# Fourth norm and second mixture in one block, with eight units' gate and up products ahead of the routing

### What does this kernel compute?

```python
x = x + attn_b(layernorm(x))        # its output projection is part of the block of the fourth norm
xn = layernorm(x)                   # fourth norm
scores = sigmoid(xn @ gate_w.T) + gate_bias                 # 64 experts
group_scores = scores.reshape(T, 8, 8).max(axis=-1)
_, sel_groups = lax.top_k(group_scores, 4)                  # 4 groups of 8
masked_scores = scores * mask(sel_groups)
topk_w, topk_i = lax.top_k(masked_scores, 6)                # 6 experts
comb[token, topk_i] = topk_w / (topk_w.sum() + 1e-8)        # routing weights
h = silu(xn @ eg_w) * (xn @ eu_w)                           # all experts, inner size 64
out = x + shared_expert(xn) + einsum(h, ed_w, comb)
```

### What was edited?

The blocks of the fourth norm and of the second mixture become one block, `second_mixture`. In it TensorE goes on to the gate and up products of units 0 to 7 right behind the logits, with three banks that each hold a gate and an up product. While the routing runs on VectorE, ScalarE makes the SiLU and also copies the up products out of PSUM, and GpSimd multiplies the two. From unit 8 on VectorE does it as before. Down products of units 1 and later start behind unit 9 and come two for each unit until they are three units behind; the routing weights are turned after unit 7 instead of after unit 2. The sigmoid's table is loaded ahead of the norm by a two-column activation. The semaphores of the first mixture are cleared in the third norm. In the routing, which the first mixture uses too, one 4-dimensional product masks the groups instead of eight small ones, one subtraction replaces a comparison and a product, and the scale of 16 moves into a fused operation.

```diff
-                    norm_phase(nc, phase("norm3", norm, "norm1"), x_own, KT, w, xnT, bank)
+                    norm_phase(nc, phase("norm3", norm, "norm1"), x_own, KT, w, xnT, bank, over=[phases["moe1"]])
-            xh, xl = (lb(s, [P, OWN * P], F16) for s in ("xh2", "xl2"))
-            score = lb("score2", [P, OWN, E], F32)
             with ExitStack() as scope:
-                xnT = scope.enter_context(nc.sbuf_tensor("xnT_4", [P, OWN * P], F32))
-                norm_phase(nc, phase("norm4", scope), x_own, OWN, w, xnT, bank, halves=(xh, xl, score),
-                           attention=(attn_tok, w["b_wo"]), over=[phases["moe1"]])
-            with ExitStack() as scope:
-                moe_phase(nc, phase("moe2", scope, "moe1"), w, x_own, OWN, xh, xl, score, wh, wl, bank, out)
+                second_mixture(nc, phase("moe2", scope, "moe1"), w, x_own, attn_tok, wh, wl, bank, out)
@@ -1726,31 +1720,29 @@
-        for g in range(GROUPS):
-            e = E // GROUPS
-            last = vector.tensor_tensor(masked[:, :, g * e:(g + 1) * e], score[:, :, g * e:(g + 1) * e],
-                                        chosen[:, :, g:g + 1].broadcast_to([P, tiles, e]), ALU.mult)
-        link(last)
+        by_group = dict(g=GROUPS, e=E // GROUPS)
+        link(vector.tensor_tensor(masked[:, :, 0:E].rearrange("p t (g e) -> p t g e", **by_group),
+                                  score[:, :, :].rearrange("p t (g e) -> p t g e", **by_group),
+                                  chosen[:, :, :].rearrange("p t (g o) -> p t g o", o=1)
+                                  .broadcast_to([P, tiles, GROUPS, E // GROUPS]), ALU.mult))
-            last = vector.match_replace(left[:, t, :], top[:, 1, t, :], masked[:, t, :], -self.BIG)
-        link(vector.tensor_tensor(score[:, :, :], left[:, :, 0:E], masked[:, :, 0:E], ALU.not_equal))
-        yield
-        link(vector.tensor_tensor(score[:, :, :], score[:, :, :], masked[:, :, 0:E], ALU.mult))
+        link(vector.tensor_tensor(score[:, :, :], masked[:, :, 0:E], left[:, :, 0:E], ALU.subtract))
-        link(vector.tensor_scalar(total[:, 1, :], total[:, 0, :], HS, None, ALU.mult))
         yield
-        link(vector.tensor_tensor(score[:, :, :], score[:, :, :],
-                                  total[:, 1, :].rearrange("p (t o) -> p t o", o=1).broadcast_to([P, tiles, E]), ALU.mult))
+        link(vector.scalar_tensor_tensor(
+            out=score[:, :, :], in0=score[:, :, :], scalar=HS,
+            in1=total[:, 0, :].rearrange("p (t o) -> p t o", o=1).broadcast_to([P, tiles, E]), op0=ALU.mult, op1=ALU.mult))
...
+    AHEAD, PAIR_BANKS, TAKEN, GATED, RING, LAG = 8, 3, 4, 12, 6, 3
+    act_g = ph.sb("act_g", [P, TAKEN, width], F32)
+    up_taken = ph.sb("up_taken", [P, TAKEN, width], F32)
+    gated = ph.sb("gated", [P, GATED, width], F32)
+    hidden = ph.sb("hidden", [P, RING, width], F32)
+    hh = ph.sb("hh", [P, RING, width], F16)
+    hl = ph.sb("hl", [P, RING, width], F16)
...
+    FIRST_DOWN_AT = 6
+    def downs_by(u):
+        return min(u - LAG, 2 * (u - AHEAD))
+    def highs_by(u):
+        return min(u - 1, 2 * (u - AHEAD + 1) + (u >= AHEAD + 4))
+    def weighted_by(u):
+        return {AHEAD: 6, AHEAD + 1: 8, AHEAD + 2: 8}.get(u, u)
+    PICK_AT = {1: AHEAD + 1, 2: AHEAD + 3}
+    picks_at = {PICK_AT.get(n, QUARTERS * n + 1): n for n in range(1, PAIRS // QUARTERS)}
...
+            def product(dst, p, m, high, low, first, last):
+                cols = slice(m * P, (m + 1) * P)
+                return split_product(nc, dst, wh[:, p, cols], wl[:, p, cols], high, low, first, last)
+            def gate_and_up(u):
+                if u >= PAIR_BANKS + AHEAD:
+                    pe.wait_ge(gated_done, u - PAIR_BANKS - AHEAD + 1)
+                elif u >= PAIR_BANKS:
+                    pe.wait_ge(raised, u - PAIR_BANKS + 1)
+                product(gate_bank(u), order[u], 0, xh[:, :], xl[:, :], True, True)
+                product(up_bank(u), order[u], 1, xh[:, :], xl[:, :], True, True).then_inc(pair_ps, 1)
+            def down(u):
+                pe.wait_ge(low_done, u + 1)
+                product(ACC, order[u], 2, hh[:, u % RING, :], hl[:, u % RING, :], u == 0, u == NU - 1)\
+                    .then_inc(down_done, 1)
+            def pick_four(n):
+                if n:
+                    pe.wait_ge(hidden_done, QUARTERS * n)
+                pe.wait_ge(comb_ready, 1)
+                for u in range(QUARTERS * n + 1, QUARTERS * (n + 1) + 1):
+                    q, a = divmod(order[u], AQ)
+                    rows = slice(q * QROWS, (q + 1) * QROWS)
+                    last = nc.tensor.matmul(weight_bank(u), w["pick"][rows, a, :], comb[rows, :], start=True, stop=True)
+                last.then_inc(weight_ps, 1)
...
+            pe.wait_ge(high_ready, 1)
+            pe.wait_ge(low_ready, 1)
+            for u in range(AHEAD):
+                gate_and_up(u)
+                if u == FIRST_DOWN_AT:
+                    down(0)
+            pe.wait_ge(weights_ready, 1)
+            for t in range(tiles):
+                last = nc.tensor.transpose(turned_weights[:, t * P:(t + 1) * P],
+                                           halves[:, t].rearrange("p q m e -> p (q m e)"), w["ident_h"][:, :])
+            last.then_inc(comb_ps, 1)
+            for u in range(AHEAD, NU):
+                gate_and_up(u)
+                if u == AHEAD:
+                    pick_four(0)
+                for d in range(max(1, downs_by(u - 1) + 1), downs_by(u) + 1):
+                    down(d)
+                if u in picks_at:
+                    pick_four(picks_at[u])
+            for d in range(downs_by(NU - 1) + 1, NU):
+                down(d)
...
+            def high(u):
+                if u:
+                    act.wait_ge(hidden_done, u)
+                else:
+                    act.wait_ge(ahead_done, 1)
+                if u >= RING:
+                    act.wait_ge(down_done, u - RING + 1)
+                nc.scalar.activation(hh[:, u % RING, :], hidden[:, u % RING, :], ACT.Copy).then_inc(high_done, 1)
+            def silu(u):
+                act.wait_ge(pair_ps, u + 1)
+                if u >= TAKEN + AHEAD:
+                    act.wait_ge(gated_done, u - TAKEN - AHEAD + 1)
+                elif u >= TAKEN:
+                    act.wait_ge(ahead_done, u - TAKEN + 1)
+                nc.scalar.activation(act_g[:, u % TAKEN, :], gate_bank(u), ACT.Silu, scale=1.0 / (XS * WS))\
+                    .then_inc(silu_done, 1)
...
+            act.wait_ge(attn_turned, 1)
+            nc.scalar.activation(attnT[:, :], ATTN, ACT.Copy).then_inc(attn_ready, 1)
+            nc.scalar.activation(warm[:, :], ident[:, 0:2], ACT.Sigmoid)
+            act.wait_ge(xn_turned, 1)
+            nc.scalar.activation(xnT[:, :], NORMED, ACT.Copy).then_inc(xnT_ready, 1)
+            nc.scalar.activation(xh[:, :], NORMED, ACT.Copy, scale=XS).then_inc(high_ready, 1)
+            act.wait_ge(logits_ps, 1)
+            nc.scalar.activation(score[:, :, :].rearrange("p t e -> p (t e)"), LOGIT[:, 0:tiles * E], ACT.Sigmoid)\
+                .then_inc(score_ready, 1)
+            for u in range(AHEAD):
+                silu(u)
+                nc.scalar.activation(up_taken[:, u % TAKEN, :], up_bank(u), ACT.Copy,
+                                     scale=(1.0 if u else HS) / (XS * WS)).then_inc(raised, 1)
+                if u == 3:
+                    high(0)
+            act.wait_ge(comb_ps, 1)
+            nc.scalar.activation(comb[:, :], turned_weights, ACT.Copy).then_inc(comb_ready, 1)
+            for u in range(AHEAD, NU):
+                silu(u)
+                for h in range(max(1, highs_by(u - 1) + 1), highs_by(u) + 1):
+                    high(h)
+            for h in range(highs_by(NU - 1) + 1, NU):
+                high(h)
+            act.wait_ge(down_done, NU)
+            nc.scalar.activation(yT[:, :], ACC, ACT.Copy, scale=1.0 / (HS * WS)).then_inc(y_ready, 1)
...
+            def gate(u):
+                dve.wait_ge(pair_ps, u + 1)
+                dve.wait_ge(silu_done, u + 1)
+                nc.vector.scalar_tensor_tensor(out=gated[:, u % GATED, :], in0=up_bank(u), scalar=1.0 / (XS * WS),
+                                               in1=act_g[:, u % TAKEN, :], op0=ALU.mult, op1=ALU.mult)\
+                    .then_inc(gated_done, 1)
+            def weighted(u):
+                if u < AHEAD:
+                    dve.wait_ge(ahead_done, u + 1)
+                else:
+                    dve.wait_ge(gated_done, u - AHEAD + 1)
+                dve.wait_ge(weight_ps, group_of(u) + 1)
+                if u >= RING:
+                    dve.wait_ge(low_done, u - RING + 1)
+                nc.vector.tensor_tensor(hidden[:, u % RING, :], weight_bank(u), gated[:, u % GATED, :], ALU.mult)\
+                    .then_inc(hidden_done, 1)
...
+            dve.wait_ge(score_ready, 1)
+            for _ in routing.steps(dve, score, halves):
+                pass
```

(148 more changed lines are left out.)

### Where does the old version spend its time?

The page is one execution under the profiler, slowest core; times in us unless marked ns, Lnnn a source line. Parts: engine busy times, 40 slices in busy tenths (PEclk is TensorE's granted clock), DMA queues, the critical chain, the costliest instruction groups (busy, mean ns, idle before and its releaser), DMA issues. The chain is left out here.

```text
span 497.2 us, 7969 instructions; the slowest of 8 cores (493.9 to 497.2 us)
## 1 busy us (share of the span) xinstructions
PE 416.1 (84%) x2617; PEld 192.6 (39%) x2617; DVE 357.8 (72%) x964; ACT 308.9 (62%) x562; POOL 186.7 (38%) x218
## 2 busy tenths in 40 slices
PE   2957998999997779899999999845568878956996
PEld 1322343233333234344444444323324434533774
DVE  2799999898976657698677876457679777027775
ACT  4856985498986654755555755425426775844674
POOL 7214366032622225445555555533301011201564
PEclk9976999799999999999999999958567999985999
DMA  5144231203100072000000000000100000000000
GB/s 136 39 108 102 74 82 33 64 18 79 50 1 0 2 190 71 1 2 0 1 0 3 1 1 0 0 2 1 42 0 1 2 0 1 2 1 2 0 3 13
DMA packets 11706, 14.02 MB, mean 28 GB/s; under 512 B 2544, under 2 KB 10224, under 8 KB 11472
## 3 DMA queue, kind: packets, MB, share of 16 engines
q1 hardware_dynamic: 11664, 13.50, 10.7%
HBM read 11.75 MB, written 0.13 MB: 24 GB/s over the span
## 5 line engine op out<-in xcount | busy, mean ns | idle before, releaser
L2218 POOL TENSOR_TENSOR hl_moe<-hidden_moe,hh_moe 128x512 f16<-128x512 f32 (+1 forms) x99 | 98.5, 995 | 90.9 <-ACT hh_moe L1998 90.8
L2020 ACT ACTIVATE act_g_moe<-ps 128x512 f32<-128x512 f32 (+1 forms) x99 | 52.1, 526 | 67.3 <-PE ps L1675 65.4
L1172 ACT ACTIVATE prob_attention<-ps 128x512 f32<-128x512 f32 x144 | 75.0, 605 | 23.7 <-PE ps L1120 23.4
L2153 DVE SCALAR_TENSOR_TENSOR gated_moe<-ps,act_g_moe 128x512 f32<-128x512 f32 (+1 forms) x96 | 57.7, 601 | 34.3 <-PE ps L1675 25.4
L1095 PE MATMUL ps<-k_stack,q_stack 128*128 128x512 f16 (+1 forms) x192 | 55.4, 361 | 9.7 <-DVE half_max_attention L1265 5.0
L2161 DVE TENSOR_TENSOR hidden_moe<-ps,gated_moe 128x512 f32<-128x512 f32 (+1 forms) x96 | 57.8, 602 | 7.3 <-PE ps L1927 4.1
L1998 ACT ACTIVATE hh_moe<-hidden_moe 128x512 f16<-128x512 f32 (+1 forms) x99 | 54.8, 553 | 6.4 <-DVE hidden_moe L2161 4.6
L1265 DVE CUSTOM_DVE_ANT_0 junk_attention<-ps,w_causal 128x512 bf16<-128x512 f32 (+3 forms) x128 | 54.8, 484 | 4.7 <-PE ps L1095 4.3
L1673 PE MATMUL ps<-x_halves,wh 128*128 128x512 f16 x132 | 50.3, 381 | 4.9 <-ACT act_g_moe L2020 2.9
L1120 PE MATMUL ps<-q_stack,k_stack 128*128 128x512 f16 (+2 forms) x192 | 50.4, 339 | 1.4 <-ACT prob_attention L1172 1.0
L1674 PE MATMUL ps<-x_halves,wl 128*128 128x512 f16 x132 | 50.0, 379 | 0.0
(11 more groups left out here) (253 smaller groups left out, 698.8 us busy)
## 6 DMA issues: line engine op xcount, KB each, us to landing
raw_weights_attention<-in_experts SPq DMA_DIRECT2D x33, 192.0 KB, 2.7
q_stack<-q_flat SPq DMA_DIRECT2D x16, 64.0 KB, 2.0
w_k_decay<-in_k_decay SPq DMA_DIRECT2D x1, 960.0 KB, 11.5
w_b_wu<-in_b_wu SPq DMA_DIRECT2D x1, 864.0 KB, 8.2
x_tok<-in_x SPq DMA_DIRECT2D x2, 256.0 KB, 3.2
q_stack<-max_neg_attention SPq DMA_DIRECT2D x32, 1.0 KB
w_b_wq<-in_b_wq SPq DMA_DIRECT2D x1, 512.0 KB, 5.9
q_stack<-q_flat SPq DMA_DIRECT2D x2, 256.0 KB, 4.0
```

What stands on the lines that cost most here:

```text
L1172: nc.scalar.activation(prob[:, n % PROBS, i, 0:width], bank(S_BANKS + t % ST_BANKS)[:, 0:width], ACT.Exp, scale=scale).then_inc(exp_done, 1)
L2020: nc.scalar.activation(act_g[:, u % RING, :], bank(GATE)[:, 0:width], ACT.Silu, scale=1.0 / (XS * WS)).then_inc(silu_done, 1)
L2153: nc.vector.scalar_tensor_tensor(out=gated[:, u % RING, :], in0=bank(UP + u % UPS)[:, 0:width], scalar=1.0 / (XS * WS), in1=act_g[:, u % R ...
L2218: nc.gpsimd.tensor_tensor(hl[:, u % RING, :], hidden[:, u % RING, :], hh[:, u % RING, :], ALU.subtract)\
```

### How fast was the old version?

| | before |
|---|---|
| time, median of 3 runs | 498.99 us |
| the profiled execution: time, span of its slowest core | 498.99 us, 497.2 us |
| span over the cores | 493.9 to 497.2 us |
| TensorE busy | 416.1 us (84%) |
| VectorE busy | 357.8 us (72%) |
| ScalarE busy | 308.9 us (62%) |
| GpSimd busy | 186.7 us (38%) |
| TensorE first works in the block of the fourth norm | at 441.37 us |
| TensorE's first product of the second mixture | at 449.16 us |

### What did the forecast say?

TensorE was taken to set the pace once the last mixture is under way, with waits before that. Savings of 5.1 us less 1.7 us of new costs gave 3.4 us, so 495.6 us, 494.0 to 497.6 in 8 of 10 cases.

### What happened to the run time?

The kernel needs nearly the same time, 0.3% less.

The changed kernel took 497.32 us (median of 10 runs, 496.45 to 498.18) against 499.02 us before: a ratio of 0.997, 95% interval 0.9961 to 0.9979, so 1.7 us (1.0 to 1.9) less. The forecast was 3.4 us less. In two later sets the same kernel was slower than the kernel before (1.0035 and 1.0038); in the profiled execution of the first of them four cores were granted a TensorE clock of only 0.81 in the last mixture. The reading here is of a trace in which all eight cores had 1.00 there (its execution took 498.04 us, the span of its slowest core is 496.3 us).

The account below looks back on a forecast made before the run.

Parts of the forecast that it names:

- work per unit stays the same afterwards, and so does the tail: Second mixture after the downs catch up, to the kernel's end: no change in time per unit or in the tail.
- the sum of the stands: TensorE's waits in the last block: 2.33 and about 1 us go, about 1 and 0.7 us come.
- the clock: Start of the last mixture: unbroken products should let TensorE's clock rise sooner, counted at only 0.5 us saved.
- The 2.33 us for the routing weights: TensorE's idle before the routing weights in the last mixture: goes, since eight units of work cover the routing.
- about 1 us behind it: Time between the turn of the routing weights and the next product: about 1 us saved.
- 1 us for the first down product: Behind unit 6, TensorE idles about 1 us while the first down waits for five GpSimd products and one low half.
- 0.7 us for catching up: While downs run two per unit, GpSimd needs 1.3 us for two low halves, as much as TensorE: 0.7 us lost.
- the 0.64 us forecast: Units 0 to 7: each of the eight products GpSimd now makes takes about 0.64 us.
- The earlier start: Step from block to block goes: first products start near 447.9 instead of 449.16 us, 1.3 us saved.
- The shorter routing lies off the path: Routing in the last mixture: shortening it saves nothing itself, as unit 7 should end after the routing does.
- The other side: GpSimd products stretch routing past unit 7, TensorE returns to half clock: 5 us more, near 500.5 us; slower 0.08.

### Why the prediction missed

**The main cause.** The change was 1.7 us faster where 3.4 us was forecast, because TensorE stood for other engines where the forecast had it working. Read from the traces of both kernels, the block from TensorE's first transpose of the attention output to its last transposes went from 52.69 to 51.31 us on the slowest core, 1.38 us. What it gained came from an earlier start (1.2 us) and less time at half clock (some 2.5 us); what it lost came from two steps that failed. One is "work per unit stays the same afterwards, and so does the tail", put at nothing: it cost 1.21 us. The other is the sum of the stands, forecast to shrink by 1.6 us (2.33 and 1 us go, 1 and 0.7 us come): they grew by about 1.1 us. A third error went the other way: the clock gave 2.5 us instead of 0.5. So it is luck that 497.3 us lies inside the range of 494.0 to 497.6 us: an error of 2.7 us was mostly hidden by one of 2.0 us.

**The work per unit and the tail.** The change puts a unit's gate and up products into one bank with one semaphore. The SiLU, which used to run under the up product, now waits for both; VectorE is late by as much, and each pick of four routing weights waits for it: 4.48 us for four units instead of 4.26, and 0.33 us more at the end, 1.21 us in all. With the gate product back in a bank of its own, with a semaphore of its own, from unit 14 on, cores at the same clock of 1.00 took 4.26 us again, and from the pick behind unit 13 to the end they took 23.35 us instead of 24.57. The Trainium skill, "PSUM — Partial Sum Buffer", section "PSUM bank collisions raise a hardware error", says that no two of TensorE, ScalarE and VectorE may be in the same bank and quadrant at once; by that, ScalarE may not read the gate product while TensorE writes the up product beside it. No run here shows such a collision.

**The stands.** The 2.33 us for the routing weights, and about 1 us behind it, went as said, but other stands took their place, and these were sized too small: 1 us for the first down product and 0.7 us for catching up. TensorE stood 1.18 us for the first low half and 1.04, 0.22 and 0.22 us for three later ones while the downs caught up (for low halves 4.0 us in all, 1.3 of it in the tail, where the kernel before had 1.0). Counted from one matmul's start to the next, all stands up to the pick behind unit 13 came to some 3.5 us before and some 4.5 us now, an estimate from the two traces; that is more than the idle times in the rows, since at full clock a matmul's row (0.27 us) is longer than the distance to the next start (0.11 us). Moving the first down product behind the first pick brought everything after it 1.6 us sooner, at a clock of 0.81 in both: the 1.18 us of its stand, and 0.4 us of the next one, which the moved product fills. GpSimd's products were slower than the 0.64 us forecast as well: three took 2.23 us. What the catching up cost by itself is read from the traces; no run took it away.

**The earlier start** (1.3 us) was nearly right: the first product comes 1.19 us sooner after the block's start.

**The clock** (0.5 us) was sized too small the other way. On the slowest cores the products ran about 8.2 us at half clock before (449.2 to 461.2 less the stands) and 3.2 us after (448.4 to 451.6); at twice the speed that is some 2.5 us, an estimate from these rows. At the pick behind unit 13, with equal work done, the change is 2.6 us ahead: 1.2 of start and 2.5 of clock, less the 1.1 by which the stands grew. After that 1.21 us go back, which leaves the 1.38.

**"The shorter routing lies off the path"** holds only because it is shorter: with the longer one put back, TensorE waited for the weights and the block grew by 0.7 us at equal clock. And the shorter routing alone, put into the kernel before, took 497.26 us against 498.83: as much as the whole change. On five of its eight cores the block took 50.4 to 50.6 us, less than the 51.0 to 51.3 of the merged block. What the merged block could add to that went, by the rows, into its shared bank and its stands for GpSimd; no run shows it free of both.

**The other side** that was named came in part: VectorE's operations did stand behind GpSimd (0.85, 0.63 and 0.80 us), but the weights were still there 1.6 us ahead of their turn. The danger was another one, which the forecast did not have: a granted clock of 0.81 on some cores. In two later sets the same kernel took 500.98 and 500.38 us, slower than the kernel before, and in its one traced execution above 500 us the cores at 0.81 took 54.7 to 55.0 us for the block, those at 1.00 took 51.2 to 51.4. Why the clock falls is not settled. It did not fall in the one profiled execution of the kernel before, in that of the shorter routing alone, in that of the changed kernel with TensorE made to wait for the routing weights after three units, nor in two of three of the change itself. Whether the first set ran on the same chip as the later ones is not known.

### What carries over to other kernels?

Where two products of a pipeline step share a PSUM bank, the reader of the first waits for the second; check whether that slack exists before trading banks for a longer run-ahead (here 1.2 us of a block of 51). Work moved to a slower engine to fill a stand has to be done before the first consumer that stands in program order: put that consumer behind the point where the slow engine is through (here 1.6 us). And try the cheap half of a change alone: here it gave as much as the whole.

### What was not expected of the hardware?

- A granted clock of 0.81, between 0.50 (1.2 GHz) and 1.00 (2.4 GHz). In the traces it came 3.8 to 5.6 us after the clock had risen to 1.00, each time for both cores of a pair (0 and 1, 2 and 3, and so on), and stayed to the end of the block. The Trainium skill, "TensorE: Matmul & The Clock Gate", section "Seeing it yourself", names a peak-current limiter that takes a whole die to 13/16 of the clock, which is 0.81. The level agrees; that one pair of a die fell while the other kept 1.00 does not (cores 2 and 3 against 0 and 1 in one execution), nor that no core fell in the first mixture (1.00 on all eight from 180 to 260 us). Whether that limiter is what acts here, no run shows.
- A fall to 0.81 cost 3.6 us of the block (54.9 against 51.3 us), twice what the change gains.
- VectorE's routing operations stretched from 0.29 to 0.80 us and from 0.23 to 0.63 us under GpSimd's products. The Trainium skill, "SBUF — State Buffer", section "Who interferes with whom", says that a VectorE operation with two SBUF inputs contends with a GpSimd operation that reads SBUF, and that the second to come is blocked; the trace agrees for the first, a subtraction with two inputs. The second is a cast with one input, and it stretched too.
